# A counting sort of graph edges places 16 columns at a time, with keys spread over the partitions by DMA, in a four-layer graph network

## The chip, the cores and the metric

The program runs on one core of one Trainium2 chip. The metric is the device time of one execution in microseconds (us); lower is better. The core has five engines with instruction streams of their own: TensorE (PE in the profile; PEld is its weight load), VectorE (DVE), ScalarE (ACT), GpSimd (POOL) and SyncE (SP). SP's stream here issues plain DMAs. POOL's stream issues the indirect ones, which gather or scatter one row for each partition by an index that lies in that partition.

## The reference

There are 3125 nodes with 256 features and 53125 edges (`src`, `dst`, `edge_weight`). Four graph attention layers follow one another. Layers 0, 1 and 3 add a self loop to every node and sum messages by destination; layer 2 has no loops and sums by source, with the edge weight in its scores. The core of layer 0, and the layout that all share:

```python
h = jnp.maximum(_layernorm(x, axis=-1), 0.0)
x = x + _L0_gnn_ref(h, edge_index, L0_gnn_W, L0_gnn_att_src, L0_gnn_att_dst, L0_gnn_bias)
...
        h = (x @ W.T).reshape(N, H, C)
        a_s = jnp.einsum('nhc,hc->nh', h, att_src)
        a_d = jnp.einsum('nhc,hc->nh', h, att_dst)
        e = jax.nn.leaky_relu(a_s[src] + a_d[dst], NEG_SLOPE)
        m = jax.ops.segment_max(e, dst, num_segments=N)
        p = jnp.exp(e - m[dst])
        denom = jax.ops.segment_sum(p, dst, num_segments=N)
        alpha = p / (denom[dst] + 1e-16)
        msg = alpha[:, :, None] * h[src]
        out = jax.ops.segment_sum(msg, dst, num_segments=N)
```

The kernel takes no order of the edges for granted and sorts first: once by destination (53125 edges and 3125 loops) and once by source (53125 edges).

## The kernel before

**Slots.** Nodes lie in 25 tiles of 128. A sorted list is cut into slots of 128 edges, and a slot belongs to one tile. `Graph` gives the list by destination 464 slots and the list by source 448 (the number of slots that any input can need, rounded to a multiple of 16). Slots that no edge needs are filled with records of -1 and index 0.

**The sorts.** `sort_edges` loads the keys in columns of 128 edges (448 columns by destination, 416 by source). A `Histogram` counts how many edges fall to each node; the first runs alone ("histogram block"), the second beside the first sort. `next_places` turns the counts into the first free place of each node (`k_table`, 128x25: low part of the key by tile). `place_edges` then finds each edge's place and scatters its record of four floats there. It goes in batches of 4 columns, 112 batches in the first sort and 104 in the second:

- ACT writes 8 diagonal matrices (`r_dlo`, `r_dhi`, L853, L854) and PE spreads them over the partitions with four matmuls of 512 columns (`r_plo`, `r_pkey`, L886 to L889).
- DVE compares: `r_loT` (L935) is the one-hot of the low parts, `r_same` (L939) counts equal keys ahead in the column, `r_lo` and `r_hi` (L924, L925) are one-hots for counting.
- PE counts into `r_pt` (L897, L900) and looks up in the table with float32 weights (`r_pl`, L909). ACT copies the table (L860).
- DVE picks and sums (`r_sel` L945, `r_found` L948); ACT copies the records and the places (`r_rec` L866, `r_idx` L869); the record buffer is reused after four batches.
- POOL issues one indirect DMA for each column (L965), four for a batch, with a wait for ACT ahead of the first.

All engines but POOL run as loops in the first sort and written out in the second; POOL loops in both. Each stage is a block: at its end all engines meet, and POOL drains its queue.

**Beside the second sort** runs `Front`, whose parts `scalar`, `tensor`, `vector` are called once for each batch: it reads back the list by destination (records, masks, joins: `s_recs`, `s_masks`) and prepares layer 0 (layer norm, transposed weights, product, rows of `feats`). `read_sorted` reads back the list by source after it, alone.

**The layers.** In each stream of a layer POOL gathers one row of features for each slot (L1557), in rings of slots. Scores go in chunks of 16 slots; the list by source has 28 chunks. DVE waits for all rows of chunk c+1 (L1849) before it begins to add the slots of chunk c (`acc`, L1947).

Of the kernel before, what the change touches and what calls it, by code (L numbers as in the profile page):

```python
# [6 lines left out]
F32 = mybir.dt.float32  # L7
BF16 = mybir.dt.bfloat16
# [27 lines left out]
class Graph:  # L36


    def __init__(self, name, edges, nodes, loops):
        self.name = name  # L40
        self.tiles = -(-nodes // P)
        self.edge_cols = -(-edges // P)
        self.loop_cols = self.tiles if loops else 0
        self.cols = -(-(self.edge_cols + self.loop_cols) // 16) * 16
        real = edges + (nodes if loops else 0)

        self.slots = -(-((real + self.tiles * (P - 1)) // P) // 16) * 16
        self.rows = self.slots // 4
        self.paired = loops
# [51 lines left out]
def build(nc, A, out):  # L101
# [8 lines left out]
    with ctx:  # L110
# [28 lines left out]
        identb = sb("identb", [P, P], BF16)  # L139
        ones = sb("ones", [P, P])  # L140
        onesb = sb("onesb", [P, P], BF16)
        n128b = sb("n128b", [P, P], BF16)
        before = sb("before", [P, P])
        notbefore = sb("notbefore", [P, 4, P], BF16)
# [15 lines left out]
        by_src.w = sb("edge_w", [P, by_src.slots], F32, by_src_arrays)  # L160


        made, made2, loaded = sig("const_made"), sig("const_made2"), sig("x_loaded")
        with ExitStack() as c, nc.Block() as block:
# [9 lines left out]
            def _(dve):  # L174
                dve.memset(ones[:, :], 1.0)
                dve.memset(onesb[:, :], 1.0)
                dve.memset(n128b[:, :], 128.0)

# [7 lines left out]
                dve.tensor_scalar(identb[:, :], iota_row[:, :], iota_col[:, 0:1], None, ALU.is_equal)  # L186
                dve.tensor_scalar(before[:, :], iota_row[:, :], iota_col[:, 0:1], None, ALU.is_gt)
                for j in range(4):
                    dve.tensor_scalar(notbefore[:, j, :], iota_row[:, :], iota_col[:, 0:1], 4096.0,
                                      ALU.is_ge, ALU.mult)  # L190
# [30 lines left out]
def sort_edges(nc, sig, sb, ps, sorts, N, T, C):  # L221
# [3 lines left out]
    iota_row, iota_col, ident, identb = C["iota_row"], C["iota_col"], C["ident"], C["identb"]  # L225
    iotab = C["iotab"]
    ones, onesb, n128b, before, notbefore = C["ones"], C["onesb"], C["n128b"], C["before"], C["notbefore"]
# [6 lines left out]
    with ExitStack() as c:  # L234
        for g, _, _, w_in in sorts:
# [9 lines left out]
            g.k_table = sb("k_table", [P, 2, B + 1, T], F32, c)  # L245
# [92 lines left out]
        with nc.Block() as block:  # L338
# [7 lines left out]
            @block.tensor  # L346
            def _(pe):
                hist[first].open(pe)
                with pe.Fori(0, first.cols // (2 * B)) as i:
                    for par in range(2):  # L350
                        hist[first].count(pe, i * 2 + par, par)
        next_places(nc, sig, sb, ps, hist[first], C, B, T)
        place_edges(nc, sig, sb, ps, first, C, B, T, hist[second])
        next_places(nc, sig, sb, ps, hist[second], C, B, T)
        front = Front(nc, sig, sb, first, C, T, [hist[g].sums for g in graphs])
        place_edges(nc, sig, sb, ps, second, C, B, T, None, front)
# [3 lines left out]
class Front:  # L360


    def __init__(self, nc, sig, sb, g, C, T, banks):
        self.nc, self.sb, self.g, self.C, self.T = nc, sb, g, C, T
        self.by_lo, self.by_other = banks
        names = ("loaded", "stored", "after", "line", "turned", "read", "masks", "joins", "steps", "weights", "zeroed", "weights_turned",
                 "weights_copied", "squared", "roots", "staged", "tile_turned", "copied", "product", "evacuated", "residual")
        self.S = {name: sig("front_" + name) for name in names}
        self.st = [sig(f"front_kept{j}") for j in range(2)]
        self.n_steps = 0  # L370

    def tile_at(self, t):

        return 34 + t * 8 // 3

    def place(self, c):
# [14 lines left out]
        H = 4  # L391
        self.wall = sb("wall", [P, 2, CH + 2 * H], F32, c)
        self.woi = sb("w_oi", [P, 2, CH], F32, c)
        self.attb = sb("w_att", [P, 2, 2 * H], F32, c)
        self.total, self.nmean, self.ss, self.var, self.std, self.rstd, self.shift = [
            sb("n_" + name, [P, T], F32, c) for name in ("total", "nmean", "ss", "var", "std", "rstd", "shift")]
        self.sq = sb("n_sq", [P, 5, CH], F32, c)
        self.hst = sb("t_st", [P, 2, CH], F32, c)
        self.hT = sb("t_T", [P, 2, 2, P], F32, c)
        self.row = sb("t_row", [P, 2, CH + 2 * H], F32, c)  # L400

    def sync(self, sp):

        S, g, T, R, W, C, A = self.S, self.g, self.T, self.g.rows, 4 * P, self.C, self.C["A"]
        sp.dma_start(self.recs[:, :, :], g.records.rearrange("(c q) f -> c q f", q=W)).then_inc(S["loaded"].sem, 16)
        slot = g.records.rearrange("(a s q) f -> a s q f", a=1, q=P)
        sp.dma_start(self.edge[0][:, :, :], slot[:, :, 0, 1:3]).then_inc(S["loaded"].sem, 16)
        sp.dma_start(self.edge[1][:, :, :], slot[:, :, P - 1, 1:3]).then_inc(S["loaded"].sem, 16)
        sp.wait_ge(S["after"].sem, S["after"].at(1))
        sp.dma_start(self.after[0:R - 1, :], g.records.rearrange("(c q) f -> c q f", q=W)[1:R, 0, 1:3]).then_inc(S["loaded"].sem, 16)  # L410
        sp.dma_start(self.woi[:, :, :], A["L0_gnn_W"].rearrange("(k p) f -> p k f", p=P)).then_inc(S["weights"].sem, 16)
        sp.wait_ge(S["zeroed"].sem, S["zeroed"].at(1))
        for h in range(4):
            r0, kk = h * 64 % P, h * 64 // P
            for side, name in enumerate(("L0_gnn_att_src", "L0_gnn_att_dst")):
                sp.dma_start(self.attb[r0:r0 + 64, kk, side * 4 + h:side * 4 + h + 1],
                             A[name][h].rearrange("(c a) -> c a", a=1)).then_inc(S["weights"].sem, 16)
        sp.wait_ge(S["line"].sem, S["line"].at(1))
        sp.dma_start(g.own_row.rearrange("(c q) -> c q", q=W), self.line[:, :]).then_inc(S["stored"].sem, 16)
        sp.wait_ge(S["masks"].sem, S["masks"].at(2))  # L420
        for k in range(MASKS):
            sp.dma_start(g.masks.rearrange("(r b k e) -> r b k e", b=4, k=MASKS, e=P)[:, :, k, :],
                         self.m[:, k, :].rearrange("r (b e) -> r b e", b=4)).then_inc(S["stored"].sem, 16)
        sp.wait_ge(S["joins"].sem, S["joins"].at(2))
        sp.dma_start(g.joins.rearrange("(a q) -> a q", a=1), self.joins[:, :, :].rearrange("a k s -> a (k s)")).then_inc(S["stored"].sem, 16)
        for t in range(T):
            sp.wait_ge(S["evacuated"].sem, S["evacuated"].at(t + 1))
            sp.dma_start(C["feats0"][t * P:(t + 1) * P, :], self.row[:, t % 2, :]).then_inc(self.st[t % 2].sem, 16)
        sp.wait_ge(S["stored"].sem, S["stored"].at(16 * (MASKS + 2)))
        for j in range(2):  # L430
            sp.wait_ge(self.st[j].sem, self.st[j].at(16 * len(range(j, T, 2))))

    def scalar(self, act, n):

        S, g, C, T = self.S, self.g, self.C, self.T
        ident, xres, R = C["ident"], C["xres"], g.rows
        if n == 0:
            act.activation(self.attb[:, :, :], ident[:, 0:16].rearrange("p (k h) -> p k h", k=2), ACT.Copy, scale=0.0).then_inc(S["zeroed"].sem, 1)
# [4 lines left out]
        if n in range(22, 27):  # L443
            i = n - 22
            act.wait_ge(S["steps"].sem, self.nmean_at(i))
            if i:
                act.wait_ge(S["squared"].sem, S["squared"].at(i))
            for j in range(5):
                t = 5 * i + j
                ins = act.activation(self.sq[:, j, :], xres[:, t, :], ACT.Square, bias=self.nmean[:, t:t + 1], accum_out=self.ss[:, t:t + 1])  # L450
            ins.then_inc(S["squared"].sem, 1)
        if n == 23:
            act.wait_ge(S["weights_turned"].sem, S["weights_turned"].at(1))
            act.activation(self.wall[:, :, 0:CH], self.by_lo[:, :].rearrange("p (k f) -> p k f", k=2), ACT.Copy).then_inc(S["weights_copied"].sem, 1)
        if n == 28:
            act.wait_ge(S["weights_turned"].sem, S["weights_turned"].at(2))
            act.activation(self.wall[:, :, CH:CH + 8], self.by_other[:, 0:16].rearrange("p (k f) -> p k f", k=2), ACT.Copy).then_inc(S["weights_copied"].sem, 1)
        if n == 31:
            act.wait_ge(S["steps"].sem, self.var_at)
            act.activation(self.std[:, :], self.var[:, :], ACT.Sqrt).then_inc(S["roots"].sem, 1)  # L460
        for t in range(T):
            par = t % 2
            if n == self.tile_at(t) + 2:
                act.wait_ge(S["tile_turned"].sem, S["tile_turned"].at(t + 1))
                if t >= 2:
# [1858 lines left out]
```

## Time and profile before

| | us |
|---|---|
| median of 3 runs | 4577.62 (4564.9 to 4579.89) |
| profiled execution, whole time | 4561.23 |
| its span in the trace | 4559.4 |
| PE / DVE / POOL / ACT busy | 3199.2 / 3269.1 / 2883.8 / 2261.9 |
| DMA, mean over the span | 99 GB/s |

Shares of the whole span are means over stages: the histogram block (28 to 125 us), the first sort (139 to 734), the second (743 to 1303), the read back by source (1303 to 1329), then layers 0 to 3. The profiled execution is 16.4 us under the median of the runs.

### The profile page before, as it was taken

Reading aid. Unit: us, or ns where it says so; the run is one execution under the profiler, and the core shown is the slowest. Engines: PE = TensorE matmul, PEld = TensorE weight load, DVE = VectorE, ACT = ScalarE, POOL = GpSimd, SP = SyncE. Lnnn points to the kernel's source line nnn. Section 1 sums busy time; section 2 is a strip of 40 time slices with the busy share of each in tenths; the row PEclk is TensorE's granted clock in tenths of the full one; section 3 lists DMA queues with packets and bytes.
Section 4 is the critical chain, followed back from the end, with each engine's and each line's share of the span. In section 5 each row is a group of like instructions: output and inputs, shape, how many; then the busy total and the mean of one; then the engine's idle time right before and its main releaser. Section 6 shows DMA issues by size and latency. Waiting matters only on the chain. (4 is left out here: it accounts for less than half of the span.)

```text
span 4559.4 us, 72742 instructions
## 1 busy us (share of the span) xinstructions
PE 3199.2 (70%) x14346; PEld 2268.2 (50%) x14434; DVE 3269.1 (72%) x11065; ACT 2261.9 (50%) x8991; POOL 2883.8 (63%) x2739
## 2 busy tenths in 40 slices
PE   2678786887727777745777775577775458888886
PEld 1566664665515555524545554344443236666664
DVE  9877775866646666674777675688787368888886
ACT  0555554656513433344666665234332536666565
POOL 0577776777757777724777770777773067777732
PEclk9755555566755666666777677566666679999998
DMA  1000000000024444424554551444443177777742
GB/s 50 2 2 2 2 2 13 13 11 12 13 71 129 132 128 128 128 31 124 142 140 139 141 133 31 132 129 132 129 128 54 55 224 219 217 207 212 205 114 65
DMA packets 237499, 449.11 MB, mean 99 GB/s; under 512 B 82142, under 2 KB 134012, under 8 KB 236732
## 3 DMA queue, kind: packets, MB, share of 16 engines
q0 software_dynamic: 130816, 317.16, 26.5%
q1 hardware_dynamic: 106374, 128.47, 8.9%
q8 instruction: 116, 1.90, 0.2%
q14 instruction: 193, 1.58, 0.1%
HBM read 415.61 MB, written 29.80 MB: 98 GB/s over the span
## 5 line engine op out<-in xcount | busy, mean ns | idle before, releaser
L1557 POOL DMA_INDIRECT rows.4<-feats,by_dst_other.1 x464 | 532.2, 1147 | 388.9 <-POOLq L1306 203.3
L1557 POOL DMA_INDIRECT rows.2<-feats,by_dst_other.1 x464 | 495.0, 1067 | 272.6 <-issue 134.7
L1557 POOL DMA_INDIRECT rows.3<-feats,by_src_other.1 x448 | 478.3, 1068 | 257.4 <-issue 131.6
L1557 POOL DMA_INDIRECT rows.1<-feats,by_dst_other.1 x464 | 495.9, 1069 | 177.8 <-issue 135.3
L965 POOL DMA_INDIRECT by_dst_records<-r_rec.1,r_idx.1 x448 | 443.3, 990 | 160.6 <-issue 127.9
L965 POOL DMA_INDIRECT by_src_records<-r_rec.2,r_idx.2 x416 | 413.3, 994 | 145.1 <-issue 105.6
L1776 ACT ACTIVATE rows.4<-rows.4,xres.1 128x65 f32<-128x65 f32 x1856 | 448.0, 335 | 0.9
L1668 PE MATMUL m_p.3<-rows.3,m_oh.3 128*128 128x260 f32 x896 | 387.3, 581 | 25.4 <-DVE rows.3 L1937 24.9
L1776 ACT ACTIVATE rows.2<-rows.2,e_prob.2 128x33 f32<-128x33 f32 x1856 | 397.9, 313 | 0.0
L1687 PE MATMUL m_p.4<-rows.4,xres.1 128*128 128x264 f32 x1044 | 316.7, 432 | 103.1 <-DVE rows.4 L1937 68.2
L1687 PE MATMUL m_p.1<-rows.1,m_oh.1 128*128 128x260 f32 x522 | 266.8, 615 | 30.6 <-issue 16.5
L1687 PE MATMUL m_p.2<-rows.2,m_oh.2 128*128 128x272 f32 x522 | 254.2, 588 | 32.2 <-issue 18.8
L1668 PEld LDWEIGHTS m_p.3<-rows.3,m_oh.3 128*128 128x128 f32 x896 | 229.3, 282 | 91.3 <-DVE rows.3 L1937 45.3
L1687 PEld LDWEIGHTS m_p.4<-rows.4,xres.1 128*128 128x128 f32 x1044 | 192.4, 205 | 145.6 <-DVE rows.4 L1937 78.4
L1955 DVE TENSOR_TENSOR acc.4<-acc.4,m_p.4 128x528 f32 x261 | 183.1, 701 | 82.3 <-PE m_p.4 L1704 38.1
L1697 PE MATMUL m_p.4<-rows.4,xres.1 128*128 128x264 f32 x812 | 237.5, 419 | 0.0
L1947 DVE TENSOR_TENSOR acc.3<-acc.3,m_p.3 128x260 f32 x448 | 189.5, 423 | 64.4 <-issue 30.2
L909 PEld LDWEIGHTS r_pl.1<-k_table.1,r_loT.1 128*128 128x128 f32 x896 | 213.9, 327 | 40.0 <-issue 28.7
L1776 ACT ACTIVATE rows.1<-rows.1,e_prob.1 128x65 f32<-128x65 f32 x928 | 225.6, 335 | 1.0
L1955 DVE TENSOR_TENSOR acc.1<-acc.1,m_p.1 128x260 f32 x261 | 110.6, 424 | 157.0 <-PE m_p.1 L1704 114.0
L1776 ACT ACTIVATE rows.3<-rows.3,e_prob.3 128x65 f32<-128x65 f32 x896 | 217.9, 335 | 0.9
L1955 DVE TENSOR_TENSOR acc.2<-acc.2,m_p.2 128x272 f32 x261 | 113.8, 436 | 141.8 <-PE m_p.2 L1704 103.3
(746 smaller groups left out, 8501.9 us busy)
## 6 DMA issues: line engine op xcount, KB each, us to landing
e_line.1<-by_dst_own_row SPq DMA_DIRECT2D x29, 512.0 KB
e_line.2<-by_dst_own_row SPq DMA_DIRECT2D x29, 512.0 KB
e_line.4<-by_dst_own_row SPq DMA_DIRECT2D x58, 256.0 KB
e_line.3<-by_src_own_row SPq DMA_DIRECT2D x28, 512.0 KB
xres.1<-by_dst_masks SPq DMA_DIRECT2D x232, 48.0 KB
e_mask.2<-by_dst_masks SPq DMA_DIRECT2D x29, 320.0 KB
rows.1<-feats,by_dst_other.1 POOLq DMA_INDIRECT x464
rows.2<-feats,by_dst_other.1 POOLq DMA_INDIRECT x464
```

What stands on the lines that cost most here:

```text
L909: ins = pe.matmul(p_look[:, j, 0:T], ohloT[:, j, :], g.k_table[:, quarter % 2, j, :], start=True, stop=True)
L965: pool.indirect_dma_start(out=g.records, out_offset=bass.IndirectOffsetOnAxis(ap=idx[:, quarter, j:j + 1], axis=0), in_=rec[:, quarter, j, ...
L1557: pool.indirect_dma_start(out=rows[:, s % RING, :], out_offset=None, in_=feats, in_offset=bass.IndirectOffsetOnAxis(ap=g.other[:, s:s + 1] ...
L1668: ins = pe.matmul(pp[:, s % BANKS, k, 0:AW], oh[:, gg % 3, j, :], rows[:, s % RING, row0[k]:row0[k] + AW], start=True, stop=True)
L1687: ins = pe.matmul(pp[:, group % BANKS, k, 0:AW], oh[:, s // 4 % 3, s % 4, :], rows[:, s % RING, row0[k]:row0[k] + AW], start=True, stop=False)
L1697: ins = pe.matmul(pp[:, bass.ds(at, 1), k, 0:AW].rearrange("p a f -> p (a f)"), oh[:, s // 4 % 3, s % 4, :], rows[:, s % RING, row0[k]:row ...
L1776: ins = act.activation(part, part, ACT.Copy, scale=prob[:, c % 2, i, heads0[k] + h:heads0[k] + h + 1])
L1947: dve.tensor_tensor(a, a, pp[:, s % BANKS, :, 0:AW], ALU.add).then_inc(S["added"].sem, 1)
L1955: dve.tensor_tensor(a, a, pp[:, group % BANKS, :, 0:AW], ALU.add).then_inc(S["added"].sem, 1)
```

## The change

- The keys and their low parts are turned on PE in the histogram block, written to DRAM as lines (`key_rows` float32, `low_rows` bfloat16), and SP loads 16 columns of each at a time with the same line sent to all 128 partitions (`lines`). The diagonals, the spreading matmuls and ACT's copies of records and places fall away.
- `place_edges` goes in trips of 16 columns: 28 and 26. `r_loT` is bfloat16, so the table goes to PE in two bfloat16 parts (`head`, `rest`). Keys are compared against `earlier`, a strictly lower triangle.
- `r_idx` holds all columns, and POOL scatters from `k_rec` itself. Its stream is written out, and waits once in 16 columns.
- `Front` is split: `FirstLayer` (layer 0's preparation) runs beside the first sort, `Lines` (the read back by destination) beside the second.
- The list by source has 440 slots, so its read back has 110 rows instead of 112, and layer 2's last chunk has 8 slots.

```diff
-        self.slots = -(-((real + self.tiles * (P - 1)) // P) // 16) * 16
+        by = 16 if loops else 8
+        self.slots = -(-((real + self.tiles * (P - 1)) // P) // by) * by
...
+                for g in graphs:
+                    R = g.cols // 4
+                    for bank, source in zip(turned[g], (g.k_f, g.k_lo)):
+                        for b in range(4):
+                            ins = pe.transpose(bank[0:R, b * P:(b + 1) * P], source[:, b * R:(b + 1) * R], ident[:, :])
+                    ins.then_inc(lined.sem, 1)
                 hist[first].open(pe)
...
+        @block.sync
+        def _(sp):
+            def lines(i):
+                if i >= 2:
+                    sp.wait_ge(S["compared"].sem, S["compared"].at(i - 1))
+                size = U * P
+                sp.dma_start(keys[:, i % 2, :, :].rearrange("p u q -> p (u q)"),
+                             g.key_rows[i * size:(i + 1) * size].rearrange("(a f) -> a f", a=1).to_broadcast([P, size])).then_inc(line_in[i % 2].sem, 16)
+                sp.dma_start(lows[:, i % 2, :],
+                             g.low_rows[i * size:(i + 1) * size].rearrange("(a f) -> a f", a=1).to_broadcast([P, size])).then_inc(line_in[i % 2].sem, 16)
+            for i in range(trips):
+                lines(i)
+                for quarter in range(4):
+                    front.sync(sp, 4 * i + quarter)
...
+                for j in range(U):
+                    column = ohloT[:, i % 2, j * P:(j + 1) * P]
+                    pe.matmul(p_look[:, j, 0:T], column, head[:, i % 2, j, :], start=True, stop=False)
+                    ins = pe.matmul(p_look[:, j, 0:T], column, rest[:, i % 2, j, :], start=False, stop=True)
...
+            onehots(0)
+            for i in range(trips):
+                turned(i)
+                before_in_column(i)
+                front.vector(dve, 4 * i)
+                beside(4 * i)
+                rests(i)
+                front.vector(dve, 4 * i + 1)
+                beside(4 * i + 1)
+                if i + 1 < trips:
+                    onehots(i + 1)
+                front.vector(dve, 4 * i + 2)
+                beside(4 * i + 2)
+                place(i)
+                front.vector(dve, 4 * i + 3)
+                beside(4 * i + 3)
...
-                pool.wait_ge(S["records"].sem, S["records"].at(1) + n)
+            for k in range(g.cols // 4):
+                if k % 4 == 0:
+                    pool.wait_ge(S["placed"].sem, S["placed"].at(k // 4 + 1))
+                if k >= 4:
+                    pool.wait_ge(scat[k % 4].sem, scat[k % 4].at(64 * (k // 4)))
                 pool.sem_inc(gate.sem, 1)
-                for j in range(B):
-                    pool.indirect_dma_start(out=g.records, out_offset=bass.IndirectOffsetOnAxis(ap=idx[:, quarter, j:j + 1], axis=0),
-                                            in_=rec[:, quarter, j, :], in_offset=None, bounds_check=limit,
+                for col in range(4 * k, 4 * k + 4):
+                    pool.indirect_dma_start(out=g.records, out_offset=bass.IndirectOffsetOnAxis(ap=idx[:, col:col + 1], axis=0),
+                                            in_=g.k_rec[:, col, :], in_offset=None, bounds_check=limit,
```

How the instructions stand. DVE in the first sort, before: from its first instruction to the end of batch 0 (`h_` names are the second histogram beside it).

```order
L661 MEMSET h_zero.2 128x64
L924 TENSOR_SCALAR r_lo.1<-iotab.1,k_lo.1 128x128 x4
L925 TENSOR_TENSOR r_hi.1<-iota_row.1,k_hi.1 128x100
L933 COPY r_sel.1<-k_far.1 128x4
L935 TENSOR_SCALAR r_loT.1<-r_plo.1,iota_col.1 128x512
L939 SCALAR_TENSOR_TENSOR r_same.1,r_sel.1<-r_pkey.1,k_f.1,ones.1 128x128 x4
L924 TENSOR_SCALAR r_lo.1<-iotab.1,k_lo.1 128x128 x4
L925 TENSOR_TENSOR r_hi.1<-iota_row.1,k_hi.1 128x100
L669 TENSOR_SCALAR h_lo.2<-iotab.1,k_lo.2 128x128 x4
L670 TENSOR_TENSOR h_hi.2<-iota_row.1,k_hi.2 128x100
L945 TENSOR_TENSOR r_sel.1<-r_pl.1,r_hi.1 128x4x25
L948 TENSOR_REDUCE r_found.1<-r_sel.1 128x4
```

POOL's first scatters follow these rows. The same place now (`r_keys` and `r_lows` are the loaded lines, `t_row` and `n_` names belong to `FirstLayer`), from the start of `turned(0)`:

```order
L986 TENSOR_SCALAR r_loT.1<-r_lows.1,iota_col.1 128x2048
L993 SCALAR_TENSOR_TENSOR r_same.1,r_sel.1<-r_keys.1,k_f.1,earlier.1 128x128 x16
L543 MEMSET t_row.1 128x264 x2
L752 TENSOR_SCALAR h_lo.2<-iotab.1,k_lo.2 128x128 x4
L753 TENSOR_TENSOR h_hi.2<-iota_row.1,k_hi.2 128x100
L1001 TENSOR_TENSOR r_rest.1<-r_pt0.1,r_head.1 128x400
L547 TENSOR_REDUCE n_total.1<-xres.1 128x5
L548 TENSOR_SCALAR n_nmean.1<-n_total.1 128x5
L752 TENSOR_SCALAR h_lo.2<-iotab.1,k_lo.2 128x128 x4
L753 TENSOR_TENSOR h_hi.2<-iota_row.1,k_hi.2 128x100
L977 TENSOR_SCALAR r_lo.1<-iotab.1,k_lo.1 128x128 x16
L978 TENSOR_TENSOR r_hi.1<-iota_row.1,k_hi.1 128x400
```

Four more rows follow (another reduce of `FirstLayer`, another batch of the histogram), and then the first places. So the first scatter now stands behind four times the sort's own work, two or three batches of the histogram and two reduces.

POOL in both sorts now, whole (`k_rec` is the prepared record array); nothing else stands between the scatters but waits:

```order
L795 IOTA h_sloti.1 25x464
L772 UNCONDITIONAL_BRANCH
L1037 UNCONDITIONAL_BRANCH
L1049 DMA by_dst_records<-k_rec.1,r_idx.1 59392x4 x448
L875 UNCONDITIONAL_BRANCH
L793 UNCONDITIONAL_BRANCH
L795 IOTA h_sloti.2 25x440
L772 UNCONDITIONAL_BRANCH
L1037 UNCONDITIONAL_BRANCH
L1049 DMA by_src_records<-k_rec.2,r_idx.2 56320x4 x416
```

The number of scatters is that of before, 448 and 416.

## Rows read from the trace of the kernel before

**Rows 1.** Windows: the two sorts and layer 0; busy us of each engine (count), clock, DMA share, GB/s.
```profile
150.00:731.00 581.00, 450.60 (x2352) 353.13 (x2403) 442.06 (x2396) 313.99 (x1220) 443.31 (x448) 0.51 0.03 2
753.00:1294.00 541.00, 421.81 (x1996) 313.17 (x2028) 374.54 (x1895) 323.85 (x1237) 413.31 (x416) 0.64 0.06 12
1400.00:1900.00 500.00, 388.58 (x1487) 259.74 (x1486) 337.06 (x1004) 189.94 (x785) 389.08 (x365) 0.65 0.45 128
```

**Rows 2.** Timeline of POOL, one scatter: start, length [idle before <- releaser].
```profile
507.92 0.98 POOL L965 DMA_INDIRECT by_dst_records<-r_rec.1,r_idx.1  x1 [0.31 <-issue]
```

**Rows 3.** Groups by line, POOL: first sort, second sort, layer 0 (1400 to 1900).
```profile
L965 POOL DMA_INDIRECT by_dst_records<-r_rec.1,r_idx.1 x448 | 443.3, 990 | 160.6 <-issue 127.9 <-ACT r_idx.1 L869 32.7
L965 POOL DMA_INDIRECT by_src_records<-r_rec.2,r_idx.2 x416 | 413.3, 994 | 145.1 <-issue 105.6 <-ACT r_idx.2 L869 39.5
L1557 POOL DMA_INDIRECT rows.1<-feats,by_dst_other.1 x365 | 391.0, 1071 | 111.2 <-issue 105.7 <-PE m_p.1 L1687 3.7 <-PE m_p.1 L1697 1.8
```

**Rows 4.** Timeline: starts of both sorts, their first and last scatters.
```profile
139.09 0.70 DVE L924 TENSOR_SCALAR r_lo.1<-iotab.1,k_lo.1 128x128 bf16<-128x128 bf16 x4
...
150.35 1.17 POOL L965 DMA_INDIRECT by_dst_records<-r_rec.1,r_idx.1  x1 [24.19 <-ACT r_idx.1 L869]
...
729.08 0.98 POOL L965 DMA_INDIRECT by_dst_records<-r_rec.1,r_idx.1  x1 [0.31 <-issue]
...
742.90 0.24 SPq L405 DMA_DIRECT2D s_recs.1<-by_dst_records  x1
...
753.30 0.99 POOL L965 DMA_INDIRECT by_src_records<-r_rec.2,r_idx.2  x1 [18.42 <-ACT r_idx.2 L869]
...
1292.28 0.98 POOL L965 DMA_INDIRECT by_src_records<-r_rec.2,r_idx.2  x1 [0.30 <-issue]
```

**Rows 5.** Source line L792, end of both sorts: POOL's drain (ns min/median/max, first and last start).
```profile
L792 POOLq DRAIN  x2: 2676/5614/8552, 731.5 to 1294.6; - x2
```

**Rows 6.** Groups and timeline of DVE: the prices of a batch, of FirstLayer's steps, of a bfloat16 line.
```profile
L614 DVE TENSOR_REDUCE n_total.1<-xres.1 128x5 f32<-128x1280 f32 x5 | 7.4, 1476 | 0.0
...
506.25 0.35 DVE L939 SCALAR_TENSOR_TENSOR r_same.1<-r_pkey.2,k_f.1,ones.1 128x128 f32<-128x128 f32 x1
506.52 0.34 DVE L939 SCALAR_TENSOR_TENSOR r_same.1<-r_pkey.2,k_f.1,ones.1 128x128 f32<-128x128 f32 x1
...
123.28 0.74 DVE L669 TENSOR_SCALAR h_lo.1<-iotab.1,k_lo.1 128x128 bf16<-128x128 bf16 x4
...
124.10 0.74 DVE L669 TENSOR_SCALAR h_lo.1<-iotab.1,k_lo.1 128x128 bf16<-128x128 bf16 x4
...
1340.10 0.75 DVE L1826 TENSOR_SCALAR e_hot.1<-e_line.1,iota_col.1 128x2048 bf16<-128x2048 bf16 x1
```

**Rows 7.** Timeline of SP and windows: a 512 KB line load of layer 0, issue and arrival.
```profile
1438.16 0.34 SPq L1569 DMA_DIRECT2D e_line.1<-by_dst_own_row  x1
1441.00:1442.00 1.00, 0.00 (x0) 0.00 (x0) 0.00 (x0) 1.00 (x5) 0.69 (x2) 1.00 0.93 344
```

**Rows 8.** Timeline of PE: four float32 transposes in the read back.
```profile
1312.03 1.02 PE L1036 MATMUL s_pl.1<-ident.1,s_recs.2 112*128 112x112 f32 x4 [41.47 <-DMA s_after.2<-by_src_records]
```

**Rows 9.** Windows within the store of the masks from 116 rows, and from 112.
```profile
820.00:840.00 20.00, 15.97 (x69) 11.76 (x68) 16.14 (x74) 10.25 (x40) 15.13 (x16) 0.50 0.28 61
1322.00:1327.00 5.00, 0.00 (x0) 0.00 (x0) 4.72 (x10) 0.00 (x0) 0.00 (x0) 0.50 0.88 229
```

**Rows 10.** Layer 2's end: window, last gather, DVE's last steps.
```profile
3445.00:3479.00 34.00, 20.46 (x66) 13.10 (x65) 21.09 (x61) 16.80 (x69) 19.73 (x19) 0.65 0.91 84
...
3472.88 0.35 DVE L1844 TENSOR_REDUCE e_scores.3<-e_po.3 128x64 f32<-128x192 f32 x1
3479.59 0.23 DVE L1849 TENSOR_TENSOR e_scores.3<-e_scores.3,rows.3 128x64 f32<-128x64 f32 x1 [6.36 <-DMA rows.3<-feats,by_src_other.1]
...
3499.86 0.43 DVE L1911 TENSOR_TENSOR acc.3<-acc.3,e_factor.3 128x260 f32 x1 [0.51 <-DVE acc.3 L1947]
...
3512.53 0.42 DVE L1947 TENSOR_TENSOR acc.3<-acc.3,m_p.3 128x260 f32 x1 [0.28 <-DVE acc.3 L1947]
```

More of the change, by code:

```diff
@@ L224, in sort_edges @@
     B = 4
[L225 to L227 removed]
+    ident = C["ident"]
     G = len(sorts)
@@ L357, in sort_edges, with __init__ @@
     read_sorted(nc, sig, sb, ps, second, C)
[L360 to L367, printed above, removed]
+class FirstLayer:
+    def __init__(self, nc, sig, sb, ps, C, T, bank):
+        self.nc, self.sb, self.ps, self.C, self.T = nc, sb, ps, C, T
+        self.p_turn = bank
+        names = ("steps", "weights", "zeroed", "weights_turned", "weights_copied", "squared", "roots", "staged", "tile_turned",
+                 "copied", "product", "evacuated", "residual")
@@ new lines, in close, with __init__ @@
+    def close(self):
+        counts = dict(steps=self.n_steps, weights=16 * 9, zeroed=1, weights_turned=2, weights_copied=2, squared=5, roots=1)
+        for name in ("staged", "tile_turned", "copied", "product", "evacuated", "residual"):
+            counts[name] = self.T
+        for name, count in counts.items():
+            self.S[name].base += count
+        for j in range(2):
+            self.st[j].base += 16 * len(range(j, self.T, 2))
+class Lines:
+    def __init__(self, nc, sig, sb, g, C, T, banks):
+        self.nc, self.sb, self.g, self.C, self.T = nc, sb, g, C, T
+        self.by_lo, self.by_other = banks
+        names = ("loaded", "stored", "after", "line", "turned", "read", "masks", "joins", "steps")
+        self.S = {name: sig("lines_" + name) for name in names}
+        self.n_steps = 0
@@ L398, in place @@
[L398 to L431, printed above, removed]
@@ L556, in vector @@
             dve.memset(g.other[:, SLOTS:SLOTS + 16], 0)
-            for j in range(2):
-                dve.memset(self.row[:, j, :], 1.0)
         if n == 1:
@@ L637, in close @@
     def close(self):
-        counts = dict(loaded=64, stored=16 * (MASKS + 2), after=1, line=1, turned=1, read=2, masks=2, joins=2, steps=self.n_steps,
-                      weights=16 * 9, zeroed=1, weights_turned=2, weights_copied=2, squared=5, roots=1)
-        for name in ("staged", "tile_turned", "copied", "product", "evacuated", "residual"):
-            counts[name] = self.T
+        counts = dict(loaded=64, stored=16 * (MASKS + 2), after=1, line=1, turned=1, read=2, masks=2, joins=2, steps=self.n_steps)
@@ L840, in ahead @@
-        def ahead(part, by):
-            return lambda n, quarter, i: part(n + by, quarter + by, i)
+        keys = sb("r_keys", [P, 2, U, P], F32, c2)
+        lows = sb("r_lows", [P, 2, U * P], BF16, c2)
+        ohlo = sb("r_lo", [P, 2, U, P], BF16, c2)
+        ohhi = sb("r_hi", [P, 2, U, T], BF16, c2)
+        ohloT = sb("r_loT", [P, 2, U * P], BF16, c2)
+        same = sb("r_same", [P, U, P], F32, c2)
+        head = sb("r_head", [P, 2, U, T], BF16, c2)
+        rest = sb("r_rest", [P, 2, U, T], BF16, c2)
@@ L871, in _ @@
-            diagonals(0, 0, 0)
-            diagonals(1, 1, 0)
-            table(0, 0, 0)
-            turns(act, [ahead(diagonals, 2), ahead(table, 1), records], [], front and front.scalar)
+            for i in range(trips):
+                front.scalar(act, 4 * i)
+                act.wait_ge(S["counts"].sem, S["counts"].at(i + 1))
+                if i >= 2:
+                    act.wait_ge(S["looked"].sem, S["looked"].at(i - 1))
+                act.activation(head[:, i % 2, :, :], p_tab[i % 2][:, 0:U, :], ACT.Copy).then_inc(S["heads"].sem, 1)
+                act.activation(g.k_table[:, (i + 1) % 2, :], p_tab[i % 2][:, U, :], ACT.Copy).then_inc(S["carried"].sem, 1)
+                for quarter in range(1, 4):
+                    front.scalar(act, 4 * i + quarter)
@@ L949, in _, with beside @@
+            def beside(n):
+                if other is not None and n < other.g.cols // 4:
+                    other.onehots(dve, n, n % 2)
             if other is not None:
                 other.start(dve)
-            onehots(0, 0, 0)
-            turns(dve, [before_in_column, ahead(onehots, 1), place], [lambda n, quarter, i: other.onehots(dve, n, quarter % 2)], front and front.vector)
+            onehots(0)
+            for i in range(trips):
+                turned(i)
+                before_in_column(i)
+                front.vector(dve, 4 * i)
+                beside(4 * i)
+                rests(i)
+                front.vector(dve, 4 * i + 1)
+                beside(4 * i + 1)
+                if i + 1 < trips:
+                    onehots(i + 1)
+                front.vector(dve, 4 * i + 2)
+                beside(4 * i + 2)
+                place(i)
+                front.vector(dve, 4 * i + 3)
+                beside(4 * i + 3)
```

569 lines of the change are left out of this document (299 added, 270 removed).

## The prediction

> **What bounds the kernel now.** I read the windows first. In the first sort [rows 1] no compute engine is busy all the time: of 581 us DVE has 442, PE 451, ACT 314 and POOL 443, and DMA moves 2 GB/s. A mean share names no bound, so I went to the groups by line for POOL [rows 3]: 448 scatters of 0.990 us, and idle time ahead of them of 160.6 us, of which 127.9 us is "issue", waiting for nothing that the profile shows. The single row [rows 2] shows the pair, 0.98 busy and 0.31 idle with no releaser but issue: about 1.28 us for a scatter. The starts of the first and the last one [rows 4] give the interval, (729.08 - 150.35)/447 = 1.295 us, and (1292.28 - 753.30)/415 = 1.299 us in the second sort. So the real interval lies only 0.01 to 0.02 us over the plain issue pair, and the 33 us put down to ACT's places [rows 3] are nearly all the same 0.3 us gap under another name: once in four columns, 112 x 0.29 = 32.5. **Both sorts are a row of POOL's scatters end to end.** PE, ACT and DVE run ahead of it. The layers are bound differently; of them only layer 2's end concerns this change.
>
> **The change, part by part.**
>
> *The scatters.* They stay 448 and 416, each with one index for each partition. The spreading matmuls, diagonals and copies that fall away had been hidden behind POOL. Gain in the steady state: the 0.01 us over the pair at best, 448 x 0.012 + 416 x 0.016 = 12 us if every wait vanished. I count none of it, since the unevenness may as well be the scatters' own.
>
> POOL's stream is now written out. The nearest row is layer 0's [rows 3], whose gathers are written out already: 105.7 us of issue for 365, 0.29 us each, against 127.9/(448 - 112) = 0.38 at most and 0.31 in the single row [rows 2]. So the gap belongs to the DMA instruction, and no gain follows. The page "Runtime: NRT & Kernel Launch" of the Trainium skill, section "Instruction fetch mechanics", says that a taken branch can break the sequential prefetch and prefers unrolling; by it, the loop's branch in four columns would be saved (a rival, below), but the trace shows no longer gap at a batch's start than inside it.
>
> *Cover on DVE.* A trip of 16 columns takes POOL 16 x 1.295 = 20.7 us. DVE in a trip [rows 6]: the turned one-hot 0.75; 16 comparisons at 0.27 = 4.3; 16 columns of one-hots at 0.82 for four = 3.3 (the histogram's instructions have the same shape); four histogram batches 3.3; `rests` 0.6 and `place` 1.5 (one and three instructions of 400 elements, by the 0.42 of 260 elements [rows 10]). `FirstLayer`: the first sort's own batches cost (442 - 112 x 0.82)/112 = 3.1 us, so 104 of them are 325 of the 375 us in the second sort [rows 1], and the whole `Front` is 50, or 1.8 a trip. Sum 15.6 us, 5 under POOL. If that cover went, each us beyond 20.7 would cost 28 in the first sort.
>
> *Histogram block.* Sixteen float32 transposes go ahead of `open` on PE, 1.02 us for four [rows 8]: 4.1 us. DVE can make two batches ahead (1.6) meanwhile, so **+2.4** (0 to 4.1).
>
> *Start of the first sort.* Before, the first scatter came at 150.35, 11.3 us after the block's start [rows 4]. Now SP issues the lines of 16 columns: 16 x 128 keys x 6 bytes x 128 partitions = 1.57 MB. The 512 KB line of layer 0 [rows 7] begins to arrive 2.8 us after its issue, at 344 GB/s; so 139.0 + 2.8 + 4.6 = 146.4. Then DVE, in the order shown: 0.75 + 4.3, memset 0.2, histogram 0.8, `rests` 0.6, reduce 1.5, histogram 0.8, one-hots 3.3, reduce 1.5, histogram 0.8, `place` 1.5, and 0.5 of handing over: 16.6. First scatter at 163.0: **+12.7** (8 to 16; less if `onehots` and PE already overlap the load, more if the load is slower).
>
> *Start of the second.* No histogram and no reduces, but the steps of `Lines`, some 2 us: 742.9 + 7.4 + 11.0 + 2.0 = 763.3 against 753.3 [rows 4]: **+10.0** (7 to 14).
>
> *Scatters beside the lines' traffic.* 1.57 MB in 20.7 us are 76 GB/s, where there were 2 and 12 [rows 1]. Layer 0's gathers take 1071 ns at 128 GB/s, the scatters 990 [rows 3]; all of the difference, scaled by 76/128, would be 0.048 us a scatter, 41 us for 864. Nothing is the lower end: the gathers move rows of 1 KB, the scatters 16 bytes. I take a quarter, 0.012 us: **+10.4** (0 to 41).
>
> *Drains.* POOL's drain at the end of the blocks is 2.7 and 8.6 us [rows 5]. The last scatters are the same ones; taken as unchanged (6 either way).
>
> *440 slots.* Layer 2 ends in DVE: a wait of 6.36 us for gathered rows at 3479.59, and the last chunk's 16 slots from 3499.86 to 3512.95 [rows 10]. The gathers there go at DMA's rate, 135 KB at 84 GB/s, 1.6 us each; eight fewer land the last ones 12.9 us earlier, which removes the 6.4 whole. Eight slots fewer to add are half of 13.1. **-13.0** (-10 to -20).
>
> *110 rows.* Loads and stores of the list by source have 110 rows instead of 112. The store from 112 rows runs at 229 GB/s, the one from 116 at 61 with a DMA share of 0.28 [rows 9]. The five us of the former would be 18.8 at the latter's rate: 0 to +14. I take **+3**, near the row of 112. The page "DMA: Bandwidth & Descriptors" of the Trainium skill, section "Why a DMA increments its semaphore by 16 and not by 1", gives the rule: a transfer uses the largest count up to 16 that divides its rows, so 16 engines for 112, 4 for 116 and 11 for 110. The share of 0.28 agrees (4 of 16 is 0.25). By it 5 us become 7.3, +2.3, in place of my 3. It speaks against this part of the change.
>
> **Sum:** 2.4 + 12.7 + 10.0 + 10.4 - 13.0 + 3 = +25.5 us. On the profiled execution's 4561.2 that is 4586.7; this execution lies 16.4 under the median of the runs (4577.6), so the median should be **4603**.
>
> **The rivals.** What a measurement of this kernel can tell from no change is about 0.3%, 13.7 us.
>
> - *The starts cost half and traffic nothing.* DVE's idle first microseconds take in part of the chain, the lines land in pieces (keys and low parts apart), scatters stay at 0.99. 1.2 + 6.4 + 5 + 0 - 13 + 2 = +2, 4579. For it: the scatters' descriptors are small, and 2 to 12 GB/s added only 4 ns [rows 3]. Against: the first place needs all 16 columns' comparisons.
> - *DVE becomes the bound.* If its instructions wait more for PE than [rows 6] show, or cost more with the table's parts, and a trip takes 23 us, the first sort grows by 28 x 2.3 = 64, and the time is about 4665. It decides from 20.7 us on. Against: 5 us of cover.
> - *The written-out stream issues faster* (the other side). If the gap falls from 0.30 to 0.25 us, 864 x 0.05 = 43 us come back, and with the lighter traffic cost (0) the sum is 25.5 - 43 - 10 = -28: 4550. It decides from 0.045 us a scatter on, (25.5 + 13.7)/864. Against: layer 0's 0.29.
>
> **How the numbers follow.** The forecast as summed, slower by 14 to 60 us: 0.61. The halved starts: 0.23, all within 0.3%. DVE bound: 0.07, slower. Faster stream: 0.09. So slower 0.68, same 0.23, faster 0.09. The range leaves out the faster stream and most of the DVE case: from 4573 (halved starts with -20 for the slots) to 4642 (traffic at its full 41 and starts at 16 and 14, which add 38).
>
> **What the profile after would show.** First scatter near 163 (plus the histogram block's 2), 11 us later in its block than before; in the second sort 10 us later; intervals of 1.295 to 1.32 us between scatters, with "issue" still ahead of nearly all; DVE with idle time in each trip, waiting for PE or for POOL's side; layer 2 without the wait before its last chunks and its end nearer by 13; the read back by source some us longer. The prediction would be wrong if the gap ahead of a scatter is not 0.3 us, if a scatter takes other than 0.99 to 1.01 us, or if POOL waits once in 16 columns for places.

## The result: 1.1% slower, and the profile after

The changed kernel takes 4619.84 us (median of 4 runs, 4613.17 to 4633.4) against 4571.26 us for the kernel before on the same chip (4 runs): ratio 1.0111, 95% interval [1.0077, 1.0146], so some 49 us more. The forecast was 25.5 us more, so about half; the measured time lies within the stated range, 4573 to 4642. The profiled execution of the changed kernel takes 4633.4 us, 13.6 over its median; 28 us of its distance to the profiled execution of before lie in layer 3 and the end, whose code the change leaves alone. Layer 3 up to POOL's drain takes 778 to 791 us in the three profiles without the change and 778 to 804 in the eleven with it. Up to the start of layer 3 (at 3606.9 us before, at 3651.5 after) the two profiles differ by 44.6 us, and the account below is of those.

The first scatters and the last ones (POOL, timeline of the changed kernel: start, length, idle before), which answer to [rows 4]:

```profile
163.05 1.17 POOL L1049 DMA_INDIRECT by_dst_records<-k_rec.1,r_idx.1  x1 [36.34 <-DVE r_idx.1 L1011]
...
760.84 0.98 POOL L1049 DMA_INDIRECT by_dst_records<-k_rec.1,r_idx.1  x1 [0.30 <-issue]
...
774.62 0.32 SPq L898 DMA_DIRECT2D r_keys.2<-by_src_key_rows  x1
...
797.49 0.99 POOL L1049 DMA_INDIRECT by_src_records<-k_rec.2,r_idx.2  x1 [30.84 <-DVE r_idx.2 L1011]
...
1342.59 0.98 POOL L1049 DMA_INDIRECT by_src_records<-k_rec.2,r_idx.2  x1 [0.30 <-issue]
```

The first sort's first scatter is at 163.05. The forecast put it at 163.0 plus 2.4 for the histogram block, so at 165.4: the near match with 163.0 is partly luck. From first to last the first sort takes 597.79 us and took 578.73; the second 545.10 and took 538.98. The groups by line (POOL, as [rows 3]) say where these 25 us are:

```profile
L1049 POOL DMA_INDIRECT by_dst_records<-k_rec.1,r_idx.1 x448 | 462.4, 1032 | 172.7 <-issue 133.0 <-DVE r_idx.1 L1011 36.6 <-DMA by_dst_records<-k_rec.1,r_idx.1 3.1
L1049 POOL DMA_INDIRECT by_src_records<-k_rec.2,r_idx.2 x416 | 419.5, 1008 | 157.4 <-issue 123.9 <-DVE r_idx.2 L1011 30.8 <-DMA by_src_records<-k_rec.2,r_idx.2 2.7
```

The gaps are the same as before; each scatter itself is longer, 1032 ns on average for 990 in the first sort and 1008 for 994 in the second. The windows (columns as in [rows 1]) show when: 180 to 500, while all engines run, and 540 to 760, when only POOL is left.

```profile
180.00:500.00 320.00, 188.07 (x1645) 123.35 (x1645) 318.30 (x1778) 36.91 (x100) 249.20 (x233) 0.64 0.34 121
540.00:760.00 220.00, 0.00 (x0) 0.00 (x0) 0.00 (x0) 0.00 (x0) 167.60 (x172) 0.50 0.03 2
```

In the first window POOL issues 233 scatters of 1.07 us, in the second 172 of 0.98 us. DVE is busy 318 of 320 us, then not at all: since `r_idx` holds every column, nothing makes it wait for POOL, and it has placed the last column at 538.3, 222 us ahead of the last scatter. In the kernel before, the buffers of four batches held it back: DVE ends at 707, 22 us ahead of the last scatter. One slow scatter and what DVE did beside it (timeline of both):

```profile
317.81 0.57 DVE L978 TENSOR_TENSOR r_hi.1<-iota_row.1,k_hi.1 128x400 bf16<-128x400 f32 x1
317.95 1.62 POOL L1049 DMA_INDIRECT by_dst_records<-k_rec.1,r_idx.1  x1 [0.30 <-issue]
318.29 0.42 DVE L568 TENSOR_TENSOR xres.1<-xres.1,t_st.1 128x256 f32<-128x256 f32 x1
```

A scatter of 1.62 us lies beside two DVE instructions that each read two arrays in SBUF (SBUF and PSUM are the two on-chip memories in which the program places its tiles, with `sb` and `ps` in the code). Such a coincidence says nothing of the cause, since the lines also arrive in this window at 121 GB/s; the experiments separate them.

### The profile page after: what moved, and what is told of

It reads as the page before. It is cut to its first block and busy times, and to the rows that moved or that the text cites. A ratio compares the mean times of both kernels' runs of the same rounds, so it can differ in the third digit from the quotient of the medians.

```text
span 4631.6 us, 63381 instructions
## 1 busy us (share of the span) xinstructions
PE 2691.4 (58%) x13218; PEld 1842.7 (40%) x13218; DVE 3103.5 (67%) x10279; ACT 1675.1 (36%) x6677; POOL 2890.0 (62%) x2731
## 3 DMA queue, kind: packets, MB, share of 16 engines
q0 software_dynamic: 130432, 316.07, 25.5%
## 5 line engine op out<-in xcount | busy, mean ns | idle before, releaser
L1638 POOL DMA_INDIRECT rows.4<-feats,by_dst_other.1 x464 | 513.3, 1106 | 430.6 <-issue 211.0
L1049 POOL DMA_INDIRECT by_dst_records<-k_rec.1,r_idx.1 x448 | 462.4, 1032 | 172.7 <-issue 133.0
L1049 POOL DMA_INDIRECT by_src_records<-k_rec.2,r_idx.2 x416 | 419.5, 1008 | 157.4 <-issue 123.9
L1769 PE MATMUL m_p.4<-rows.4,xres.1 128*128 128x264 f32 x1044 | 337.8, 455 | 91.6 <-DVE rows.4 L2020 69.0
L1779 PE MATMUL m_p.4<-rows.4,xres.1 128*128 128x264 f32 x812 | 243.0, 426 | 0.0
```

Source lines behind the costliest of these rows:

```text
L1049: pool.indirect_dma_start(out=g.records, out_offset=bass.IndirectOffsetOnAxis(ap=idx[:, col:col + 1], axis=0), in_=g.k_rec[:, col, :], in_ ...
L1638: pool.indirect_dma_start(out=rows[:, s % RING, :], out_offset=None, in_=feats, in_offset=bass.IndirectOffsetOnAxis(ap=g.other[:, s:s + 1] ...
L1769: ins = pe.matmul(pp[:, group % BANKS, k, 0:AW], oh[:, s // 4 % 3, s % 4, :], rows[:, s % RING, row0[k]:row0[k] + AW], start=True, stop=False)
L1779: ins = pe.matmul(pp[:, bass.ds(at, 1), k, 0:AW].rearrange("p a f -> p (a f)"), oh[:, s // 4 % 3, s % 4, :], rows[:, s % RING, row0[k]:row ...
```

## The experiments

The measure below is a sort's **excess**: the time from its first scatter's start to its last, less 1.283 us (the length of scatter and gap when nothing runs beside) for each interval, 447 and 415. Before, it is 5.2 and 6.5 us; in the changed kernel 24.3 and 12.7. Each excess is read from one profile. Five kernels whose DVE does the same work in the sorts (the changed one, In order, Two lines, Lines twice, 448 slots) have 24.0 to 24.3 us in the first sort and 11.7 to 12.7 in the second, so a difference within these bounds says nothing. Where only one time of a kernel was taken, only stretches of its profile are compared.

**In order (base).** The places come from a ramp, DVE's search is done and not used:

```diff
+            pool.iota(places[:, :], [[P, g.cols]], base=0, channel_multiplier=1).then_inc(ordered.sem, 1)
...
-                    pool.indirect_dma_start(out=g.records, out_offset=bass.IndirectOffsetOnAxis(ap=idx[:, col:col + 1], axis=0),
+                    pool.indirect_dma_start(out=g.records, out_offset=bass.IndirectOffsetOnAxis(ap=places[:, col:col + 1], axis=0),
```

> The changed kernel, but the places come from a ramp (128 x column + partition), so the output is not the reference's; all the work of the sorts is still done. It is the base for two runs that take work out. Scatters stay unique without the search. If what lengthens a scatter is what runs beside it, the first sort keeps the changed kernel's picture: about 1.38 us from scatter to scatter while the other engines run, 1.283 after, some 24 us in all over 447 x 1.283. If it were the random order of the places in DRAM, the 24 us would fall to 5 or less.

Measured: 24.1 and 12.4 us. The order of the places in DRAM costs nothing measurable, and Two lines and Few compares can be read against this.

**Two lines.** The same, with SP's line loads ended after trip 1:

```diff
                 if i >= 2:
-                    sp.wait_ge(S["compared"].sem, S["compared"].at(i - 1))
+                    return
```

> As f1, and lines are loaded for the first two trips only (later trips compare against old lines; places are the ramp). Theory A, the lines' traffic lengthens the scatters: the 24 us in the first sort over the plain 1.283 fall to about 5 to 8, and in the second from 13 to about 5. Theory B, DVE at full pace beside POOL does it: still 20 or more in the first.

Measured: 24.2 and 12.4. The same window of this run (as above):

```profile
180.00:500.00 320.00, 187.14 (x1646) 122.13 (x1647) 318.31 (x1778) 36.85 (x100) 249.14 (x233) 0.66 0.06 13
```

13 GB/s in place of 121, and again 233 scatters in 249.1 us. Traffic, on which my term rested, is no part of it.

**Lines twice.** The changed kernel and 1 MB more in each trip:

```diff
+                sp.dma_start(more[:, :], g.key_rows[i * U * P:(i + 1) * U * P].rearrange("(a f) -> a f", a=1).to_broadcast([P, U * P])).then_inc(extra.sem, 16)
```

> The changed kernel with the key lines loaded a second time in each trip, into a buffer that nothing reads: 2.6 MB instead of 1.6 in a trip. Theory A, traffic: the 24 us in the first sort over the plain interval become about 38, and 13 in the second about 21. Theory B, DVE: they stay within 3 us.

Measured: 24.1 and 12.0, at 193 GB/s:

```profile
180.00:500.00 320.00, 185.71 (x1648) 122.14 (x1646) 318.31 (x1778) 36.86 (x100) 248.98 (x233) 0.66 0.55 193
```

From 13 to 193 GB/s POOL's 233 scatters stay within 0.2 us.

**Few compares.** In order, with a quarter of the comparisons:

```diff
-                for j in range(U):
+                for j in range(0, U, 4):
                     ins = dve.scalar_tensor_tensor(
```

> As f1, with 4 of 16 comparisons in a trip (12 x 0.27 = 3.3 us of DVE's work in a trip of 14.3 left out; places are the ramp), and all the lines' traffic. Theory A, traffic: the same bytes in a shorter time, the 24 us stay within 2. Theory B, DVE: they fall with DVE's work, by about a quarter, to 18 or 19.

Measured: 17.6 and 8.0, with all the lines' traffic. This is theory B: DVE's instructions lengthen the scatters.

**DVE held** to POOL's pace:

```diff
+                if i >= 2:
+                    dve.wait_ge(scat[3].sem, scat[3].at(64 * (i - 1)))
                 turned(i)
```

> The changed kernel, but DVE begins trip i only when the scatters of trip i-2 have landed, so everything is spread over the whole sort, as before the change. Theory A (bytes) and theory B (DVE's instructions) without more: the same work beside the same scatters, so about the same 24 us in all, spread thinly (1.33 throughout). Theory C, pace: an engine in step with POOL collides less: the sum falls to 5 to 10 us in the first sort.

Measured: 20.9 and 15.5, 36.4 in all against 36.9. DVE is now busy 213.55 of 320 us, and the cost is spread over both halves of the sort. So running ahead is not the fault: in sum the same instructions cost the same, though the first sort has 3.4 us less and the second 2.9 more.

**Triangle in PSUM.** Each comparison reads key lines and a triangle. Before, the lines were in PSUM; now both are in SBUF. Here the triangle is in PSUM:

```diff
+        earlier = ps("r_earlier", [P, P], F32, c2)
...
+            dve.tensor_copy(earlier[:, :], C["earlier"][:, :]).then_inc(copied.sem, 1)
```

> The changed kernel, but the triangle that the comparisons multiply by lies in PSUM, so each comparison has one input in SBUF and one in PSUM, as before the change (there the key lines were in PSUM). Traffic is out as a cause (24.2 us without the lines, 24.1 with half as many again). Theory B2, the comparisons hold POOL up because both inputs are in SBUF: taking out 12 of 16 gave 24.1 to 17.6 us in the first sort and 12.4 to 8.0 in the second, so all 16 changed should give about 15.5 and 6.6. Rival B1, any DVE instruction beside POOL costs it alike: still 24 and 12.5. DVE's comparisons may take longer or shorter by some ns; DVE has cover.

Measured: 4593.49 us (8 runs), ratio to before 1.006 [1.004, 1.008]. Its POOL groups:

```profile
L1052 POOL DMA_INDIRECT by_dst_records<-k_rec.1,r_idx.1 x448 | 453.0, 1011 | 172.7 <-issue 134.5 <-DVE r_idx.1 L1012 36.6 <-DMA by_dst_records<-k_rec.1,r_idx.1 1.5
L1052 POOL DMA_INDIRECT by_src_records<-k_rec.2,r_idx.2 x416 | 417.5, 1004 | 157.6 <-issue 125.4 <-DVE r_idx.2 L1012 30.9 <-DMA by_src_records<-k_rec.2,r_idx.2 1.2
```

The excess is 14.9 in the first sort (15.5 expected) and 10.7 in the second (6.6 expected). DVE works as much as before in the window (318.33 of 320 us), with the same number of comparisons of nearly the same length (337 ns, 349 with two SBUF inputs), so in the first sort where the second operand lies is worth 9.4 us by itself. Single scatters beside comparisons show it directly, in the changed kernel (first two rows) and with the triangle in PSUM:

```profile
185.42 1.06 POOL L1049 DMA_INDIRECT by_dst_records<-k_rec.1,r_idx.1  x1 [0.30 <-issue]
...
185.57 0.34 DVE L993 SCALAR_TENSOR_TENSOR r_same.1<-r_keys.1,k_f.1,earlier.1 128x128 f32<-128x128 f32 x1
...
184.03 0.98 POOL L1052 DMA_INDIRECT by_dst_records<-k_rec.1,r_idx.1  x1 [0.30 <-issue]
...
184.06 0.34 DVE L994 SCALAR_TENSOR_TENSOR r_same.1<-r_keys.1,k_f.1,r_earlier.1 128x128 f32<-128x128 f32 x1
```

Of all scatters that have comparisons beside them for more than 0.7 of their plain length, the mean is 1.04 us in the first sort and 1.06 in the second of the changed kernel (80 and 73 scatters); with the triangle in PSUM it is 0.98 in both (79 and 64), as before the change (46 and 49). So the comparisons cost nothing in the second sort either once the triangle is in PSUM. That its excess falls by 2.0 us only has another reason in the trace: 11 scatters of over 1.3 us now meet the long turned one-hot (`r_loT`, 128x2048), where one did. Why they meet it more often is open. The page "SBUF — State Buffer" of the Trainium skill, section "Who interferes with whom", states that a DVE instruction with two inputs in SBUF contends with a GpSimd instruction that reads SBUF, since the second input comes over a read interface that the two share. The traces agree for the comparisons: 1.04 and 1.06 us with two inputs in SBUF, 0.98 with one.

**Pieces.** The two long DVE instructions of a trip in four pieces each:

```diff
-                dve.tensor_tensor(ohhi[:, i % 2, :, :], iota_row[:, 0:T].unsqueeze(1).to_broadcast([P, U, T]),
+                for q in range(0, U, 4):
+                    ins = dve.tensor_tensor(ohhi[:, i % 2, q:q + 4, :], iota_row[:, 0:T].unsqueeze(1).to_broadcast([P, 4, T]),
```

> The changed kernel, with the two long DVE instructions of a trip in four pieces each: the one-hots of the high parts (128x400, 0.57 us, two SBUF inputs) and the turned one-hot (128x2048, 0.75 us). If a scatter waits for the end of the DVE instruction that it meets, long instructions cost more than their share; the pieces should take 3 to 6 us off the first sort's 24 and 2 to 4 off the second's 12.5. Rival: only DVE's busy time counts, which grows a little: no change or 1 us more.

Measured: 15.5 and 11.8. In the first sort 8.8 us for the same elements in shorter instructions, more than expected; in the second 0.9, less, and not clear of the 11.7 to 12.7 above. The run does not separate the two instructions. `r_hi` has two inputs in SBUF. `r_loT` has one, the loaded line, which before the change lay in PSUM: scatters with `r_loT` beside them for over 0.3 of their plain length take 1.20 us on average in the changed kernel's first sort (21), 1.03 with the pieces (27) and 0.98 before the change (104). So here, too, an operand went from PSUM to SBUF; a run with `r_loT` reading PSUM again was not made.

**Places first.** Trip 0 does the sort's own steps ahead of the histogram and `FirstLayer`:

```diff
+                if i == 0:
+                    turned(0)
+                    rests(0)
+                    before_in_column(0)
+                    place(0)
+                    onehots(1)
```

> The changed kernel, but in trip 0 DVE and PE do the sort's own steps first, and the second histogram's batches, the first layer's steps and the next one-hots after the places. First scatter of the first sort from 163.0 to about 155 to 157 (three histogram batches 2.5, two reduces 3, one-hots 3.3 leave the chain), of the second about 4 to 8 earlier. If the chain of the first places is what it costs, the whole kernel gains 10 to 14 us against the changed one. Rival: trip 1 is then late, and POOL waits that much after its first 16 scatters; then under 3 us come of it.

Measured: 4600.36 us (5 runs), 1.0078 [1.0052, 1.0105] to before. The first scatter comes at 155.3, 7.8 us earlier, and then the rival shows, in POOL's timeline:

```profile
175.06 0.97 POOL L1062 DMA_INDIRECT by_dst_records<-k_rec.1,r_idx.1  x1 [0.30 <-issue]
183.47 1.51 POOL L1062 DMA_INDIRECT by_dst_records<-k_rec.1,r_idx.1  x1 [7.43 <-DVE r_idx.1 L1014]
```

After 16 scatters POOL waits 7.4 us for trip 1: what was put behind the first places is ahead of the second ones, and 0.9 of the 7.8 us are left at the first sort's end. In the second sort, with no histogram beside it, the first scatter comes 6.4 us earlier behind the first sort's last, and 5.7 of these are kept. So 6.6 us in all, where 10 to 14 were expected, or under 3 by the rival; the intervals of the two ratios, this one and the changed kernel's, overlap.

**448 slots**, one part undone:

```diff
-        by = 16 if loops else 8
+        by = 16
```

> The changed kernel with 448 slots by source, as before the change. If my terms for 440 slots hold (13.0 in layer 2, less 3 for rows of 110 in the read back), layer 2 is longer by 13 and the read back by source shorter by 3: 10 us slower than the changed kernel. The traces of before and after show only 7 us in layer 2: then it is 7 longer, and 5 in all. Rival: the difference in layer 2 is a shift of an execution and not of the slots, under 2 us.

Measured: 4621.79 us, 1.0136 [1.01, 1.0171]; against the changed kernel's own ratio nothing can be told. In the profile, layer 2 up to POOL's drain takes 636.6 us and 632.6 with 440 slots, the part behind it 59.0 and 56.9, so 6.1 us in all, near the 7 of the second expectation.

**POOL out.** The kernel before with its scatters written out:

```diff
-            turns(pool, [scatter], [])
+            for i in range(trips):
+                for quarter in range(Q):
+                    scatter(i * Q + quarter, quarter, i)
```

> The kernel before, with only POOL's scatters written out and not in a loop. My prediction: no change, intervals of 1.295 and 1.299 us, total within 3 us of before. Rival (the taken branch costs a fetch): the intervals fall to 1.283 or less. Second rival: a written-out stream fetches more, and one scatter in about 31 is longer by 0.6 us, as the changed kernel shows; then 448/31 x 0.6 = 9 us more in the first sort.

Measured: 4562.83 us (10 runs) against 4564.24 (14 runs), ratio 1.0 [0.9978, 1.0021]; excess 5.3 and 7.0. Neither rival shows.

**All repairs** (triangle in PSUM, pieces, first places first, histogram and `Front` one trip later on every engine):

```diff
+                if i:
+                    front.vector(dve, 4 * i - 4)
+                    beside(4 * i - 4)
+                    rests(i)
```

> The changed kernel with the triangle in PSUM, the long instructions in pieces, the first places ahead of everything else, and the histogram's and the first layer's steps one trip later, so that the second trip's places are not late either. First scatter at about 155 (sort 1) and 10 us after its block's start plus 6 (sort 2), without the stall of 7 us after 16 scatters. Excess over 1.283: 12 and 5 us. Sum against the changed kernel: 8 + 7 for the starts, 12 + 7 for the scatters, 34 us; so about 4586, or 10 us over before. If it came out at before or under, the remaining +25 of the sum would have been mis-sized elsewhere.

Measured: 4580.24 us (12 runs), 1.0023 [1.0003, 1.0043] to before. First scatter at 155.63 with no stall after it, excess 13.0 and 9.2 (12 and 5 expected). By the ratios four fifths of the loss are recovered, and it is still not faster than before. The two repairs of the scatters do not add up: 9.4 and 8.8 us by themselves in the first sort, 11.3 together, in a kernel that also has other steps one trip later. So 7.7 us over the kernel before are left there, and 2.6 in the second sort. What they come from is open. `FirstLayer`, whose 25 additions with two inputs in SBUF (`xres`, `t_st`) moved beside the first sort, is a candidate that no run moves back.

**Before, with 440 slots** (the slot count and layer 2's half chunk, nothing else):

```diff
+        by = 16 if loops else 8
+        self.slots = -(-((real + self.tiles * (P - 1)) // P) // by) * by
```

> The kernel before with one part of the change, 440 slots by source. By my prediction: 13.0 less in layer 2, 3 more in the read back, so 10 us faster. By the traces of the changed kernel with 440 and with 448 slots (637 or 633 us in layer 2 up to POOL's last gather, 59 and 57 behind it, read back the same within 2): 4 to 7 us faster, 0.1%, at the edge of what can be measured.

Measured: 4554.49 us (12 runs) against 4562.92 (27 runs), ratio 0.9975 [0.9957, 0.9993]. It is the fastest version here, and the one part of the change that is shown to gain.

## Why the prediction came out as it did

| term | forecast | profile after |
|---|---|---|
| histogram block | +2.4 | +0.6 |
| start of the first sort | +12.7 | +12.1 |
| start of the second | +10.0 | +12.5 |
| scatters, both sorts | +10.4 | +25.2 |
| layer 2, 440 slots | -13.0 | -7.1 |
| read back, 110 rows | +3 | +1.2 |
| drains | 0 | 0 |
| sum | +25.5 | +44.5 |

- **The bound** was read rightly. The sorts are rows of scatters, the gap is 0.305 us in every kernel here, and removing PE's and ACT's work gained nothing.
- **The starts** came out nearly as the chain said, in the first sort by two small misses that cancel in part: DVE uses the lines at 145.8, 6.3 us after their issue and not 7.4, and the chain behind them takes 17.3 us and not 16.6. In the second sort DVE waits 5.23 us for lines that are there at 783.07, 8.5 us after their issue and not 7.4. Three loads of `Lines` are issued right behind them; in All repairs, where these come after two trips' lines, it is 6.6. And `Lines` costs more than 2 us, some 3.4.
- **The step that failed is "Scatters beside the lines' traffic"**, 10.4 us where 25.2 were measured, inside its bound of 41. Its mechanism was wrong as well as its size: from 13 to 193 GB/s nothing moves. I had put the difference between a gather of layer 0 and a scatter down to traffic, and took the cover on DVE to be only a question of whether DVE is late. That the measured time still lies in the range is luck as far as this term goes: the upper bound of 41 us was priced from the traffic. One of the forecast's own signs of being wrong showed, too, a scatter outside 0.99 to 1.01 us: 1.032 in the first sort, at intervals of 1.337 where 1.32 was the most. What the change does is to put the second input of 864 comparisons in SBUF and to make two instructions of a trip four times as long; these lengthen POOL's scatters. With both undone (All repairs), the scatters take back 11.3 of the 19.1 us in the first sort and 3.5 of the 6.1 in the second; the rest stays open.
- **"DVE with idle time in each trip"** was wrong too: 318 of 320 us busy. I had counted its trip nearly right (15.6 us, measured (538.3 - 162.0)/27 = 13.9), but not seen that nothing holds it back any more. The held run shows that this costs nothing in sum.
- **440 slots** is the other term that was mis-sized, 13.0 for 7.1. Half of the last chunk went as forecast, to 6.5 us (3550.91 to 3557.38), and the last chunk's scores wait for no rows any more (3530.62):

```profile
3510.24 0.23 DVE L1932 TENSOR_TENSOR e_scores.3<-e_scores.3,rows.3 128x64 f32<-128x64 f32 x1 [3.44 <-DMA rows.3<-feats,by_src_other.1]
...
3530.62 0.19 DVE L1932 TENSOR_TENSOR e_scores.3<-e_scores.3,rows.3 128x32 f32<-128x32 f32 x1
...
3550.91 0.43 DVE L1994 TENSOR_TENSOR acc.3<-acc.3,e_factor.3 128x260 f32 x1 [0.51 <-DVE acc.3 L2030]
...
3556.96 0.42 DVE L2030 TENSOR_TENSOR acc.3<-acc.3,m_p.3 128x260 f32 x1 [0.28 <-DVE acc.3 L2030]
```

  The chunk before still waits 3.44 us, as it did before the change (3.37). But the 6.36 us of the last chunk's old wait [rows 10] were not a gain of their own. DVE waits as long in sum for gathered rows in layer 2, 56.1 us after 54.7, in 23 waits instead of 20. The last gather is issued 4.7 us earlier in the layer and not 12.9, and the last chunk's scores only 0.5 us earlier (662.5 us from the start of the layer's stream, 663.0 before). The whole is 6 to 9 us in the pairs of profiles, and 8.4 in the medians of 12 and 27 runs.
- **110 rows**: from the last scatter to layer 0's first gather it is 37.7 us before and 38.9 after, 37.9 with 448 slots: +1.2 for the +3 of the sum. The sign agrees with the estimate of +2.3 from the page "DMA: Bandwidth & Descriptors" of the Trainium skill, section "Why a DMA increments its semaphore by 16 and not by 1"; the size is half of it.
- **The rivals.** The written-out stream gains nothing, as the direct run shows. DVE never became the bound by being late. The starts cost 24.6 us, more than the 22.7 of the sum and not half of it.

## What to carry to other kernels

Work that is hidden behind an engine can still slow it: ask of each moved operand not only whether the other engine is late, but where the operand lies. Beside POOL's indirect DMAs it paid here to have one input of DVE's comparisons in PSUM, and to keep DVE's instructions short. And where the bound is a fixed price times a count (here 1.283 us a scatter), removing other engines' work gains nothing, while a longer first trip is paid in full.

## What the runs showed of the hardware that was not expected

- Loads broadcast by SP at 193 GB/s lengthen POOL's small indirect writes by nothing measurable (233 scatters, 249.0 to 249.2 us).
- 448 DVE comparisons with both inputs in SBUF cost POOL 9.4 us more than the same ones with one input in PSUM: a scatter beside them takes 1.04 to 1.06 us and not 0.98.
- The same elements in pieces of 128x100 and 128x512 instead of 128x400 and 128x2048 cost POOL 8.8 us less in the first sort, and 0.9 in the second, which is not clear of the spread. Which of the two instructions matters was not separated.
